# A four-stage vision block on one core: VectorE's normalising and statistics placed in other rows of a pair

### What does this kernel compute?

```python
def reference(x, ...):
    x = x + _L0_conv_ref(_gn(x), ...)   # attention in 7x7 windows, 4 heads
    x = x + _L1_conv_ref(_gn(x), ...)   # 3x3 conv, then a 64x64 product
    x = x + _L2_conv_ref(_gn(x), ...)   # focal modulation
    x = x + _L3_conv_ref(_gn(x), ...)   # nearest of 512 codes
    return x

def _gn(v, G=32, eps=1e-05):
    g = v.reshape(B_, H_, W_, G, C_ // G)
    m = jnp.mean(g, axis=(1, 2, 4), keepdims=True)
    s = jnp.var(g, axis=(1, 2, 4), keepdims=True)
    return ((g - m) / jnp.sqrt(s + eps)).reshape(v.shape)
```

### What does the change do?

VectorE's work is the same in sum and stands in other rows. The statistics of the next input are split: four pieces in row 3, three pieces and the averages in row 4. The first norm's reciprocal root on GpSimd goes from row 4 to row 5, and what VectorE keeps of it as well, there ahead of `values`. The conv input's parts 1, 2 and 3 are normalised in rows 1, 2 and 3 (before: 1 and 2 in row 1, 3 in row 2), the last ahead of row 3's `values`. Of the seven context pieces, four stay in row 7 and three go to row 0 of the next pair, behind the first context group's results and ahead of `values`.

```diff
--- before.py
+++ after.py
@@ -528,7 +528,7 @@
                 def pair(t, second, first, third):
 
                     for r in range(WPR):
-                        n = {1: second, 4: first}.get(r)
+                        n = {1: second, 5: first}.get(r)
                         if n is not None:
                             norm(n)
                         late = third if r == WPR - 1 else None
@@ -776,12 +776,13 @@
 
                     return buf[:, bass.ds(t % 2, 1), lo:hi].rearrange("p o n -> p (o n)")
 
-                def input_parts(t):
+                def input_parts(t, pieces):
                     v.wait_ge(x_loaded, 16 * t + 16)
-                    for c in range(NCH):
+                    for c in pieces:
                         v.sem_inc(passed, 1)
                         ins = v.bn_stats(in_parts[:, c, :], half(x_in, t, CH * c, CH * c + CH))
-                    ins.then_inc(in_stats, 1)
+                    if c == NCH - 1:
+                        ins.then_inc(in_stats, 1)
 
                 def window_row(t, r, b):
 
@@ -861,13 +862,15 @@
                         ins = v.bn_stats(conv_parts[:, k, :], half(x, t, ROWPOS * k, ROWPOS * k + ROWPOS))
                     ins.then_inc(conv_stats, 1)
 
-                def context_input(t, n):
+                def context_norm(t, n):
 
                     v.wait_ge(gn_rstd, n + 1)
                     v.tensor_copy(norm3[:, bass.ds(t, 1), 0:1].rearrange("p o s -> p (o s)"), rstd[:])
                     v.scalar_tensor_tensor(norm3[:, bass.ds(t, 1), 1:2].rearrange("p o s -> p (o s)"), halves[:, 0:1], -1.0,
                                            rstd[:], ALU.mult, ALU.mult)
-                    for c in range(NCH):
+
+                def context_input(t, pieces):
+                    for c in pieces:
                         v.tensor_scalar(x_n[:, CH * c:CH * c + CH], half(x, t, CH * c, CH * c + CH),
                                         halves[:, 0:1], rstd[:], ALU.subtract, ALU.mult).then_inc(xn_ready, 1)
 
@@ -907,9 +910,16 @@
                         if front:
                             biased(R + 1, 1 - b, 0)
                         tail_done((r - 1) % WPR, "B")
+                        if r == 0 and second_pair:
+                            context_input(t - 2, range(4, NCH))
                         if r == 1 and second is not None:
                             v.wait_ge(gn_rstd, second + 1)
                             conv_input(t - 1, 0)
+                        if r == 3 and tail:
+                            conv_input(t - 1, 3)
+                        if r == 5 and first is not None:
+                            keep_first(first)
+                            v.wait_ge(norm1_ready, t + 2)
                         if r == WPR - 1 and tail:
                             averages(third, conv_parts[:], conv_stats, NCONV * t)
                         if front:
@@ -926,28 +936,25 @@
                         if back:
                             row_stats(*row)
                         if r == WPR - 1 and tail:
-                            context_input(t - 1, third)
+                            context_norm(t - 1, third)
+                            context_input(t - 1, range(4))
                         if r == 0 and second is not None:
                             averages(second, stats8[:], row_stats_in, WPR * t)
-                        if r == 1 and second is not None:
-                            conv_input(t - 1, 1)
-                            conv_input(t - 1, 2)
-                        if r == 2 and tail:
-                            conv_input(t - 1, 3)
+                        if r in (1, 2) and tail:
+                            conv_input(t - 1, r)
                         if r == 3 and first is not None:
-                            input_parts(t + 1)
+                            input_parts(t + 1, range(4))
+                        if r == 4 and first is not None:
+                            input_parts(t + 1, range(4, NCH))
                             averages(first, in_parts[:], in_stats, t + 2)
                         if front:
                             sums(R + 1, 1 - b, 1)
-                        if r == 4 and first is not None:
-                            keep_first(first)
-                            v.wait_ge(norm1_ready, t + 2)
 
                 v.memset(q_diag[:], 0.0)
                 v.memset(ctx_t[:], 0.0)
                 v.memset(x_pad[:], 0.0).then_inc(cleared, 1)
                 v.wait_ge(cleared, 1)
-                input_parts(0)
+                input_parts(0, range(NCH))
                 averages(0, in_parts[:], in_stats, 1)
                 keep_first(0)
                 v.wait_ge(norm1_ready, 1)
@@ -967,6 +974,7 @@
 
                 into_stream(LAST, WPR - 1)
                 row_stats(LAST, WPR - 1)
+                context_input(LAST - 1, range(4, NCH))
                 for g in range(NFG):
                     context(LAST - 1, g)
                 averages(END2, stats8[:], row_stats_in, WPR * T)
@@ -977,7 +985,8 @@
                     convolved(LAST, p)
                     conv_stats_of(LAST, p)
                 averages(END3, conv_parts[:], conv_stats, NCONV * T)
-                context_input(LAST, END3)
+                context_norm(LAST, END3)
+                context_input(LAST, range(NCH))
                 for g in range(NFG):
                     context(LAST, g)
```

### What does the profiler show before the change?

One profiled execution on the slowest core, in us unless ns is written; L12 is line 12 of the kernel. 1 busy time (PEld: TensorE's weight loads), 2 busy tenths in 40 slices (PEclk: granted clock), 3 DMA queues, 4 the chain that ended last, 5 costly groups with the idle time before them and its releaser, 6 DMA issues. The chain is left out here.

```text
span 4800.1 us, 91433 instructions
## 1 busy us (share of the span) xinstructions
PE 4010.7 (84%) x30967; PEld 2582.1 (54%) x30967; DVE 3858.9 (80%) x7626; ACT 1998.5 (42%) x3620; POOL 2037.0 (42%) x1392
## 2 busy tenths in 40 slices
PE   3888888888888888887799999978788888878885
PEld 2665566556555565564577777754333333333431
DVE  4788888787787888885588888866888988988986
ACT  2544444444444444441344444434344444434431
POOL 2433333333333333331000000003888888888887
PEclk9999999889888998897799999988899999989986
DMA  2012222333322213341445544432433343343332
GB/s 56 15 40 59 56 52 49 70 70 70 70 54 56 59 41 70 70 82 43 117 135 140 138 135 135 137 101 35 85 72 58 70 72 71 58 84 71 58 58 44
DMA packets 623214, 354.47 MB, mean 74 GB/s; under 512 B 555008, under 2 KB 583680, under 8 KB 616576
## 3 DMA queue, kind: packets, MB, share of 16 engines
q1 hardware_dynamic: 509952, 323.92, 27.4%
q0 software_dynamic: 112896, 25.74, 6.2%
HBM read 241.46 MB, written 151.46 MB: 82 GB/s over the span
## 5 line engine op out<-in xcount | busy, mean ns | idle before, releaser
L1669 POOL DMA_INDIRECT y_out<-codes_d,code x768 | 1197.1, 1559 | 267.5 <-issue 188.3
L1103 PE MATMUL psum<-lev_hi,mats 112*112 112x448 f32 x2560 | 791.5, 391 | 33.5 <-DVE lev_lo L1218 28.7
L517 POOL TENSOR_TENSOR prob<-prob,top 98x784 f32<-98x784 f32 x256 | 385.0, 1504 | 816.7 <-DVE top L802 816.7
L1484 PE MATMUL psum<-codes,x_s 64*128 64x512 f32 x1536 | 504.2, 737 | 217.0 <-DVE code L1768 211.7
L524 POOL TENSOR_TENSOR prob<-prob,inv 98x784 f32<-98x784 f32 x256 | 384.4, 1502 | 519.3 <-DVE inv L822 518.0
L1768 DVE FIND_INDEX8 code<-best,psum 128x8 uint32<-128x512 f32 x784 | 534.4, 690 | 0.0
L1103 PEld LDWEIGHTS psum<-lev_hi,mats 112*112 112x112 f32 x2560 | 451.1, 178 | 148.7 <-issue 34.4
L1761 DVE MAX8 best<-psum 128x8 f32<-128x512 f32 x784 | 504.6, 684 | 21.2 <-PE psum L1487 14.4
L573 ACT ACTIVATE prob_t<-psum 98x392 f32<-98x392 f32 x512 | 255.2, 498 | 608.0 <-PE psum L651 607.9
L629 PE MATMUL psum<-k_heads,q_diag 128*98 128x196 f32 x2048 | 450.7, 358 | 67.3 <-issue 46.2
L1103 PE MATMUL psum<-lev_lo,mats 112*112 112x448 f32 x1280 | 498.3, 389 | 0.0
(11 more groups left out here) (179 smaller groups left out, 7379.2 us busy)
## 6 DMA issues: line engine op xcount, KB each, us to landing
bands_d<-parts_d SPq DMA_DIRECT2D x56, 756.0 KB, 11.1
mats<-bands_d SPq DMA_DIRECT2D x128, 245.0 KB
ctx_d<-ctx_t SPq DMA_DIRECT2D x16, 1792.0 KB, 11.1
x_in<-in_x SPq DMA_DIRECT2D x16, 1568.0 KB, 6.4
resid_d<-x SPq DMA_DIRECT2D x16, 1568.0 KB, 5.9
gated_d<-acc SPq DMA_DIRECT2D x64, 392.0 KB, 2.9
x_in<-resid_d SPq DMA_DIRECT2D x16, 1568.0 KB, 7.1
g_in<-gated_d SPq DMA_DIRECT2D x16, 1568.0 KB, 15.4
```

Of the source, the lines that this page charges most:

```text
L517: pool.tensor_tensor(rows[h], rows[h], top[b][:, cols[h]].unsqueeze(2).broadcast_to([2 * TOK, HSC, TOK]), ALU.subtract).then_inc(less_top, 1)
L1103: ins = pe.matmul(bank[NB * l + h][0:RPW, 0:IH * RP], mats[l][b][:, part, o, :], x, start=(o == 0 and n == 0), stop=(o == NMAT[l] - 1 and ...
L1484: pe.matmul(banks[m], x_s[g % 2][p, k, :], codes[p, :], start=True, stop=False)
L1669: pool.indirect_dma_start(dst, None, codes_d, bass.IndirectOffsetOnAxis(ap=code[j % RING][m][:, 0:1], axis=0), compute_op=ALU.add).then_in ...
```

### What were the times without the change?

| | us |
|---|---|
| median of 3 runs | 4802.09 |
| lowest, highest | 4785.83, 4805.16 |
| the profiled execution | 4802.16 |
| its span | 4800.1 |

### Faster or slower?

Run time went down by 1.2%.

| | median us | lowest to highest |
|---|---|---|
| before | 4803.62 | 4785.83 to 4805.57 |
| with the change | 4740.68 | 4736.63 to 4744.10 |

The ratio is 0.9877, with a 95% interval of 0.9852 to 0.9902: 63 us, or 1.2%, faster.

What follows compares the result with a forecast made beforehand. TensorE, the longer engine of the first stage, was taken to stop for VectorE's masked values. 3.1 us saved less about 0.6 lost gives 2.5 a pair; 15 pairs take 37 us off 4802: 4765 us predicted, range 4735 to 4793.

Steps and rivals of the forecast that it cites:

- The length of the stop in row 4: Row 3 to 4: four of seven statistics pieces stay ahead of row 4's scores and values, taking 3.1 us off TensorE's path.
- What moved behind it: Late row 4: the other three statistics pieces and the averages are swallowed by VectorE's waits for TensorE in row 5.
- the slow projections: Behind row 4's stop: projections take 1.67 us instead of 0.83; a shorter stop sparing them gains up to 2 us a pair.
- The price of the conv parts: Row 3: 1.02 us of conv normalising ahead of the values, ready at 649.15 for 649.54, loses about 0.6 us.
- The context pieces: Next row 0: three moved pieces, 1.3 of 3.04 us, should be swallowed; TensorE's wait for the first two pieces stays.
- The way to the slower side: VectorE without slack in rows 0, 3, 5: stop moves to row 5, 35 us more, 4837; chance of slower 0.06.

### Why was the prediction right, and what it sized wrongly?

The main cause of the measured 63 us is one stop of TensorE, made shorter, and the low clock that had followed it. The first stage works on pairs of images, each in eight rows of windows, 0 to 7; the times a pair below are means over 13 pairs of one trace of each kernel. Before, VectorE did the seven statistics of the next input and their averages (5.2 us) in row 3, ahead of row 4's scores and masked values, and TensorE waited 0.95 us for the one and 3.75 for the other. With three pieces and the averages moved behind row 4's values, one stop of 1.63 us is left. With this part of the change alone, the conv and context work staying where it was, the kernel took 4702.6 us against 4801.4; with the conv parts alone moved 4795.5 and with the context part alone 4801.2, neither of which can be told from before.

- **The length of the stop in row 4: right.** 3.1 us of VectorE's work were to leave the path, and the stops fell from 4.70 to 1.63, by 3.07.
- **What moved behind it: right.** The three pieces and the averages were to be swallowed by VectorE's waits of row 5. In the changed kernel row 5's values are done at 669.5 us, TensorE uses them at 671.26, and no stop appears.
- **The term that was sized wrongly is the clock.** The prediction gave 2.5 us a pair as the likeliest gain and kept the slow projections as an extra of "up to 2 us", if the stop should become short enough. It is no extra: rows 4 and 5 together shrank by 5.2 us, of which 3.07 are the stop and 2.1 are shorter busy time of TensorE with the same instructions, the clock. The granted clock of the stretch around row 4's stop was 0.72 before, partly at the lower of the two levels (1.2 GHz), and 1.00 after, all of it at 2.4 GHz. In the 5 us behind that stop the granted clock was low (below 0.95 on average) in 13 of 13 pairs before and in 3 of 13 after. Rows 7, 0 and 1 gave another 0.8 a pair, 0.6 of it busy time: behind row 7's stop of 2.52 us, which the change left as long as it was, the clock was low in 13 of 13 pairs before and in 11 of 13 after. That is why 63 us came out and not 37, still inside the range of 4735 to 4793. By the Trainium skill, "TensorE: Matmul & The Clock Gate", section "A second HAM failure mode: psum-queue depth-cycling", short stops between groups of matmuls are enough for the clock to swing between its two levels, and the swings cost throughput beyond the stops; the traces here agree, with 2.1 us of clock beside 3.07 of stop.
- **The price of the conv parts: right in kind, too small.** 0.6 us a pair were put down for row 3, and the row grew by 1.35, from 12.31 to 13.66. The part moved ahead of row 3's values takes 1.02 us, as counted. What was left out is that part 2 came into row 2 in place of part 3, and takes 1.65 us there where part 3 took 1.02. That is 1.65 us more ahead of row 3's values, which had 0.39 us to spare. A new stop of 1.08 us came of it (1.65 less 0.39 would be 1.26), and the row grew by 0.27 us beyond the stop. Beside the split statistics the conv parts cost 28 us: 4730.9 us with them, 4702.6 without. This error and that of the clock pointed opposite ways: the split of the statistics was worth 99 us where the prediction's 3.1 us a pair make 46. With 0.6 us a pair for the conv parts beside those 99, the kernel would have come to about 4711 us (an estimate), below the range; that it came out inside is in part luck.
- **The context pieces: right within a few microseconds.** They were to vanish in VectorE's waits of row 0. TensorE's wait of row 1 grew from 1.93 to about 2.2 us in the pairs that have it; alone they changed nothing (1.0009, 0.9997 to 1.0021), beside the split statistics they cost 5 us, and beside the statistics and the conv parts 10.
- **The way to the slower side**, that the stop would merely move to row 5 and the other parts be paid in full (4837 us), failed at row 5, where VectorE had the slack.

The change is thus one good part and two that do not help: with the conv and context work left where it was, the kernel takes 4702.6 us instead of 4740.7.

What stays open is why the clock was kept behind one stop and lost behind an equal one. With the conv parts alone moved the stops of rows 4 and 7 were as long as before (3.75 and 2.52 us), yet the low clock followed row 7's in 6 pairs in place of 13, and in rows 4 and 5 it lasted less long (a granted clock of 0.96 in place of 0.91 on average); this made up for 1.35 us a pair. No run here set the clock apart from the placing of the work, so its share is read from the traces, as TensorE's shorter busy time in rows 4 and 5, and not shown by a run of its own. Over the whole kernel TensorE was busy 34.7 us less with the change, by the same instructions, which is over half of the 63 us.

### What carries over to other kernels?

Work that is off the bottleneck engine costs what it puts in front of that engine's next input, not what it lasts: look for the instruction on which the bottleneck engine stops, and move the lump just behind it, into a row where the helper waits. Undo each part of such a rearrangement by itself, since here one part gained 99 us and another took 28 back. When a stop of TensorE goes away, count the matmuls behind it at the full clock as a term of the sum and not as a chance, read that from the granted clock and not from the first matmul alone, and trust a difference of under half a per cent only when the rows of the trace confirm it, as the clock can hide a new stop: here one of 1.08 us a pair, with which the kernel took 4795.5 us against 4801.4.

### What did the runs show of the hardware?

**The clock does not go by the length of a stop alone.** Over the traces of this case the granted clock was below 0.95 in the 5 us behind a stop in 0 of 39 stops of 1.08 us, in 4 of 52 of 1.60 to 1.63 us, in 12 of 13 of 3.19 us and in 37 of 39 of 3.75 us. But behind row 7's stop of 2.52 us it was low in anything from 2 to 13 of 13 pairs, by where other work stood, and with only the averages of the next input's statistics moved, in 7 of 13 of one and the same run. What decides between them was not found. The executions of one kernel went from 4785 to 4807 us before (19 of them) and from 4786 to 4812 with the conv parts alone moved (ten); that the clock makes this spread is a guess.

**A normalising of 784 elements took more than twice as long on VectorE beside a GpSimd product.** Before, parts 1 and 2 of the conv input followed each other in row 1, of 784 elements a partition each. The line's instructions in the kernel before, 624 to 646 us (minimum, median and maximum in ns):

```profile
L840 DVE TENSOR_SCALAR x_pad<-x,halves,rstd x3: 677/1016/1655, 627.2 to 643.9; 128x784 f32 x2, 128x728 f32 x1
```

The part of 728 elements took 1.02 us, so the two of 784 took 1.65 and 0.68. GpSimd's timeline there, first in the kernel before:

```profile
626.98 1.50 POOL L524 TENSOR_TENSOR prob<-prob,inv 98x784 f32<-98x784 f32 x1 [1.86 <-DVE inv L822]
```

and in the changed kernel, beside its part 2 at 633.68:

```profile
633.40 1.50 POOL L524 TENSOR_TENSOR prob<-prob,inv 98x784 f32<-98x784 f32 x1 [1.86 <-DVE inv L823]
```

In the kernel before, the first of the two parts ran beside this product and the second after it. In the changed kernel each follows in its own row on the first sums, beside a product of its own, and each takes 1.65 us: their mean went from 1.17 to 1.65 us. All the 784-element parts of the two traces fall so: 15 of 32 before and 30 of 32 with the change lay beside a product, and each of these took 1.65 us; each of the others took 0.68. The two others of the changed kernel are those of its last pair, where GpSimd makes no products (2164 to 2170 us):

```profile
L841 DVE TENSOR_SCALAR x_pad<-x,halves,rstd x4: 677/854/1147, 2165.3 to 2167.6; 128x784 f32<-128x784 f32 x2, 128x840 f32<-128x840 f32 x1, 128x728 f32<-128x728 f32 x1
```

The slow part above began 0.28 us behind its product and ended 0.43 us behind the product's end, as if it had waited for the most part of it. The part of 728 elements did not suffer: before, it took 1.02 us beside the whole of this product,

```profile
643.60 1.50 POOL L524 TENSOR_TENSOR prob<-prob,inv 98x784 f32<-98x784 f32 x1 [1.86 <-DVE inv L822]
```

and 1.02 us in the last pair, with none beside it. By the Trainium skill, "GPSIMD Engine Reference", section "Specifications", GpSimd's interfaces to SBUF are shared with VectorE, with contention for VectorE instructions in a two-port mode or with two SBUF inputs. The times of the 784-element parts fit that; the traces do not show in which mode a part ran, and why the size makes the difference stays open. To split a lump over rows can cost more than its sum when each piece then falls beside the other engine's work: here the two parts took 3.3 us instead of 2.3.
